# Macaron layer, attention: the squares of Q and K as two float16 parts in place of one float32 operand

**Profile.** How to read it: one execution, slowest core, us unless ns; L and a number is a source line. 1 busy time by engine, 2 the same in 40 slices (tenths; PEclk the granted TensorE clock), 3 DMA queues, 4 the chain that set the end, 5 groups by cost and what they waited for, 6 DMA issues and landing times.

```text
span 748.7 us, 15276 instructions
## 1 busy us (share of the span) xinstructions
PE 706.1 (94%) x5773; PEld 542.1 (72%) x5773; DVE 515.2 (69%) x1154; ACT 375.3 (50%) x583; POOL 305.2 (41%) x264
## 2 busy tenths in 40 slices
PE   6859999999999998999999999976999999999995
PEld 3336887887887883787778777844778778878874
DVE  7665677686686654568777876565677766766862
ACT  2516356357347434455565556430744653663560
POOL 5244467567566521011011100034065765765642
PEclk9958999999999999999999999987999999999998
DMA  9919943433331008021022101112315124322000
GB/s 302 263 34 365 301 125 97 146 114 98 121 105 34 30 29 280 29 86 58 29 86 84 56 28 58 58 56 65 135 61 165 57 92 142 98 92 91 8 2 1
DMA packets 52128, 76.46 MB, mean 102 GB/s; under 512 B 6174, under 2 KB 44388, under 8 KB 51752
## 3 DMA queue, kind: packets, MB, share of 16 engines
q1 hardware_dynamic: 44392, 62.25, 25.6%
q0 software_dynamic: 7680, 13.46, 5.7%
HBM read 60.16 MB, written 27.33 MB: 117 GB/s over the span
## 4 chain that ended last, share of the span: by engine, by line
PE 80%; DVE 9%; issue 3%; ACT 3%; DMA 2%; POOL 1%; POOLq 0%; SPq 0%; DVEq 0%; ACTq 0%
PE ps L1032 28%; PE ps L1043 19%; PE ps L862 15%; PE ps L1048 9%; PE ps L1013 2%; PE ps L1126 2%; PE ps L892 1%; PE ps L883 1%; DMA xe<-tok,slot_id 1%; DVE r_st L1360 1%; ACT r_xn_both L736 1%; PE ps L1155 1%; DVE rows L1694 1%; DVE a_st L1596 1%; DVE rows_first L1681 1%
## 5 line engine op out<-in xcount | busy, mean ns | idle before, releaser
L1530 DVE TENSOR_TENSOR arena<-r_xn_both,arena 128x640 f16<-128x640 f32 x128 | 120.0, 940 | 81.0 <-ACT r_xn_both L771 80.8
L771 ACT ACTIVATE arena<-ps,b_cols 128x640 f16<-128x640 f32 x128 | 101.7, 795 | 76.3 <-PE ps L1032 45.6
L601 POOL DMA_INDIRECT xe<-tok,slot_id x80 | 102.6, 1283 | 52.4 <-issue 52.4
L1032 PE MATMUL ps<-xT_hi,w_hi 128*128 128x320 f16 x512 | 111.4, 299 | 0.1
L1032 PE MATMUL ps<-xT_hi,w_lo 128*128 128x320 f16 x512 | 111.3, 299 | 0.0
L1032 PE MATMUL ps<-xT_lo,w_hi 128*128 128x320 f16 x512 | 111.3, 299 | 0.0
L771 ACT ACTIVATE r_xn_both<-ps,b_cols 128x640 f32<-128x640 f32 x128 | 101.0, 789 | 0.0
L610 POOL TENSOR_SCALAR w_hi<-w_sb 128x1024 f16<-128x1024 f32 x32 | 89.2, 2818 | 0.3
L758 ACT CAST xT_hi<-ps 128x512 f16<-128x512 f32 (+1 forms) x48 | 23.1, 517 | 131.5 <-PE ps L1013 131.5
L1043 PE MATMUL ps<-w_hi,arena 128*128 128x256 f16 x640 | 80.4, 273 | 0.1
L1048 PE MATMUL ps<-w_hi,arena 128*128 128x256 f16 x640 | 80.3, 273 | 0.0
(11 more groups left out here) (223 smaller groups left out, 1282.6 us busy)
## 6 DMA issues: line engine op xcount, KB each, us to landing
w_sb<-in_L_ffn_w_dram SPq DMA_DIRECT2D x32, 1024.0 KB, 6.0
tok<-rows_first SPq DMA_DIRECT2D x2, 2064.0 KB, 11.9
tok<-rows SPq DMA_DIRECT2D x8, 516.0 KB, 3.4
rows_first<-in_L_attn_x_dram SPq DMA_DIRECT2D x8, 512.0 KB, 8.1
out_dram<-rows SPq DMA_DIRECT2D x8, 512.0 KB, 3.0
x<-x_rows SPq DMA_DIRECT2D x7, 512.0 KB, 3.9
b_sb<-in_L_ffn_b_dram SPq DMA_DIRECT2D x2, 1024.0 KB, 6.5
xe<-tok,slot_id POOLq DMA_INDIRECT x80, 4.7
```

The lines of the kernel that those rows point to most:

```text
L601: pool.indirect_dma_start(xe[n % 2][:, s, :], None, tok[ph], bass.IndirectOffsetOnAxis(ap=slot_id[:, e * NS + s:e * NS + s + 1], axis=0), ...
L771: nc.scalar.activation(dst.rearrange("p (a t) -> p a t", a=2), ps[:, b:b + 2, 0:HALF], ACT.Relu, scale=H_SCALE / W_SCALE, bias=b1_cols[:, ...
L1032: mm = nc.tensor.matmul(ps[:, b + a, 0:HALF], w_part[:, k, m * P:(m + 1) * P], x_part[:, k, a * HALF:(a + 1) * HALF], start=(k == 0 and i ...
L1530: nc.vector.tensor_tensor(hT_lo[:, m, :], h_full[:, m % 2, :], hT_hi[:, m, :], ALU.subtract).then_inc(s_hlo, 1)
```

**Starting point.**

- median of 3 runs: 751.26 us (749.74 to 751.68)
- the profiled execution: 750.4 us, span 748.7 us
- mean granted clock: 0.972
- TensorE (PE) busy: 706.1 us (94%)
- VectorE (DVE) busy: 515.2 us (69%)
- ScalarE (ACT) busy: 375.3 us (50%)
- chain that ended last: PE 80%, DVE 9%, issue 3%, ACT 3%

**Computes.**

```python
def _feature_map(x, R):                      # x: Q or K by head, HEAD_DIM = 16
    x = x / math.sqrt(HEAD_DIM)
    proj = jnp.einsum('bhnd,dm->bhnm', x, R)
    sq_norm = jnp.sum(x * x, axis=-1, keepdims=True)
    return jnp.exp(proj - 0.5 * sq_norm)
q_prime, k_prime = _feature_map(q, R), _feature_map(k, R)
kv = jnp.einsum('bhnd,bhne->bhde', k_prime, v)
z = 1.0 / (jnp.sum(q_prime, axis=-1) + 1e-08)
out = jnp.einsum('bhnd,bhde,bhn->bhne', q_prime, kv, z)
...
return out @ Wo.T + bo
```

**Change tried.** ScalarE's Square writes the squares scaled by 1/16 (`SQ_SCALE` is 4, and both the scale and the bias are divided by it). ScalarE then casts them to float16 (`sq_hi`, two instructions of 128x1024), and VectorE writes what is left, also in float16 (`sq_lo`, two instructions). TensorE makes two float16 products with a float16 `minus_half_h` in place of the float32 one. V's evacuation and the statistics of batch n+2 go behind the shift of the routed rows on VectorE. Some semaphores are merged.

```diff
@@ scalar
-                nc.scalar.activation(qk2[:, c, :], ps[:, 4 + c, :], ACT.Square, scale=1.0 / W_SCALE,
+                nc.scalar.activation(qk2[:, c, :], ps[:, 4 + c, :], ACT.Square, scale=1.0 / (SQ_SCALE * W_SCALE),
                                      bias=qk_bias[:, c:c + 1]).then_inc(s_qk2, 1)
+            def squares_high(n, r):
+                for i in range(0, 2):
+                    at = slice(KD * i, KD * (i + 1))
+                    act.wait_ge(s_qk2, 2 * KD * (n + 1))
+                    if r >= 1:
+                        act.wait_ge(s_fps, 2 * KD * n)
+                    nc.scalar.copy(sq_hi[:, at, :], qk2[:, at, :]).then_inc(s_sqhi, 1)
...
                 if early:
                     heads_in(n, r, 3)
+                    squares_high(n, r)
@@ tensor
                         if c == 0:
                             pe.wait_ge(s_qk, 2 * KD * (n + 1))
-                            pe.wait_ge(s_qk2, 2 * KD * (n + 1))
+                            pe.wait_ge(s_sqlo, 2 * n + 1)
                         product(ps[:, 4 + c, :], [(r_hi[:, :], qk_hi[:, c, :]), (r_hi[:, :], qk_lo[:, c, :]),
-                                                  (r_lo[:, :], qk_hi[:, c, :]),
-                                                  (minus_half_head[:, :], qk2[:, c, :])]).then_inc(s_fps, 1)
+                                                  (r_lo[:, :], qk_hi[:, c, :]), (minus_half_h[:, :], sq_hi[:, c, :]),
+                                                  (minus_half_h[:, :], sq_lo[:, c, :])]).then_inc(s_fps, 1)
+                    pe.wait_ge(s_sqlo, 2 * (n + 1))
                     for j in range(NJ):
                         for m in range(KD):
...
-                                          (qk_lo[:, c, at], r_hi[:, :]), (qk2[:, c, at], minus_half_head[:, :])])
+                                          (qk_lo[:, c, at], r_hi[:, :]), (sq_hi[:, c, at], minus_half_h[:, :]),
+                                          (sq_lo[:, c, at], minus_half_h[:, :])])
@@ vector
+            def squares_low(n, r, i):
+                at = slice(KD * i, KD * (i + 1))
+                dve.wait_ge(s_sqhi, 2 * n + i + 1)
+                nc.vector.tensor_tensor(sq_lo[:, at, :], qk2[:, at, :], sq_hi[:, at, :],
+                                        ALU.subtract).then_inc(s_sqlo, 1)
...
                 if early:
                     heads_low(n, r, 3)
+                    squares_low(n, r, 0)
                     if r >= 2:
                         dve.wait_ge(s_x2, 2 * (n - 1))
                     nc.vector.tensor_tensor(xb[r % 2][:, :, :], x1[r % 2][:, :, :],
                                             bo_sb[:, :, :].to_broadcast([P, NJ, D]), ALU.add).then_inc(s_xb, 1)
-                    dve.wait_ge(s_vps, n + 1)
...
                 if r < NBAT - 1:
                     norm_shift(n + 1, hn, r + 1)
                 if late:
...
                     route_stats(b, hb, rb)
+                if early:
+                    squares_low(n, r, 1)
+                if late:
+                    route_shift(b, hb, rb)
+                if early:
+                    values(n, r)
                 if r < NBAT - 2:
                     norm_stats(n + 2, h + 1, r + 2)
-                if late:
-                    route_shift(b, hb, rb)
```

More of the change, by code:

```diff
@@ L27 @@
 R_SCALE = 16.0
+SQ_SCALE = 4.0
 def macaron_kernel(nc, x, Wq, bq, Wk, bk, Wv, bv, Wo, bo, R, wg, w1, b1, w2, b2, out):
@@ L69, in macaron_kernel @@
         minus_half_head = sb("minus_half_head", [P, P])
+        minus_half_h = sb("minus_half_h", [P, P], F16)
         rank_i = sb("rank_i", [P, E], I32)
@@ L180, in macaron_kernel @@
         qk2 = in_arena(0, 2 * KD)
+        sq_hi = in_arena(2 * KD, KD).rearrange("p k t -> p (k t)").bitcast(F16).rearrange("p (k t) -> p k t", k=2 * KD)
+        sq_lo = xs[:, :, :].rearrange("p s d -> p (s d)").bitcast(F16)[:, 0:2 * KD * SEQ].rearrange(
+            "p (k t) -> p k t", k=2 * KD)
         o_tok = in_arena(3 * KD, KD).rearrange("p k t -> p (k t)")
@@ L229, in macaron_kernel @@
         s_const = sem("s_const")
-        s_lanes = sem("s_lanes")
         s_heads = sem("s_heads")
@@ L286, in macaron_kernel @@
         s_fsum = sem("s_fsum")
-        s_wg_in = sem("s_wg_in")
         s_fexperts = sem("s_fexperts")
@@ L310, in macaron_kernel @@
         s_tok = sem2("s_tok")
-        s_xe_zero = sem("s_xe_zero")
         s_bias_pe = sem("s_bias_pe")
@@ L352, in macaron_kernel @@
         s_qk2 = sem("s_qk2")
+        s_sqhi = sem("s_sqhi")
+        s_sqlo = sem("s_sqlo")
         s_qkhi = sem("s_qkhi")
@@ L560, in _ @@
             pool.wait_ge(s_const, N_CONST)
-            pool.tensor_copy(lane[:, :], lane_i[:, :]).then_inc(s_lanes, 1)
-            pool.tensor_copy(full[:, :], full_i[:, :]).then_inc(s_lanes, 1)
+            pool.tensor_copy(lane[:, :], lane_i[:, :]).then_inc(s_const, 1)
+            pool.tensor_copy(full[:, :], full_i[:, :]).then_inc(s_const, 1)
             def first_rstd(n):
@@ L586, in _ @@
                              .to_broadcast([P, KD, NH])).then_inc(s_heads, 1)
-            pool.tensor_scalar(minus_half_head[:, :], same_head[:, :], -0.5 * W_SCALE * R_SCALE, None, ALU.mult).then_inc(s_heads, 1)
+            pool.tensor_scalar(minus_half_head[:, :], same_head[:, :], -0.5 * SQ_SCALE * SQ_SCALE * W_SCALE * R_SCALE, None, ALU.mult).then_inc(s_heads, 1)
+            pool.tensor_scalar(minus_half_h[:, :], same_head[:, :], -0.5 * SQ_SCALE * SQ_SCALE * W_SCALE * R_SCALE, None, ALU.mult).then_inc(s_heads, 1)
             def route_rstd(n, h, r):
@@ L627, in slots_out @@
                         gather(n + 2, s)
-            pool.wait_ge(s_xe_zero, 2)
+            pool.wait_ge(s_zero, 3)
             pool.wait_ge(s_tok_first, 32)
@@ L711, in _ @@
             act.wait_ge(s_const, N_CONST)
-            act.wait_ge(s_lanes, 2)
+            act.wait_ge(s_const, N_CONST + 2)
             for n in range(HB + 1):
@@ L724, in _ @@
             nc.scalar.mul(b1_cols[:, :], ps[:, 1, 0:E * FM], H_SCALE).then_inc(s_bias, 1)
-            nc.scalar.mul(qk_bias[:, :], ps[:, 1, E * FM:E * FM + 2 * KD], QSCALE).then_inc(s_bias, 1)
+            nc.scalar.mul(qk_bias[:, :], ps[:, 1, E * FM:E * FM + 2 * KD], QSCALE / SQ_SCALE).then_inc(s_bias, 1)
             nc.scalar.mul(qk_bias_up[:, :], ps[:, 1, E * FM:E * FM + 2 * KD], w_scale(0)).then_inc(s_bias, 1)
@@ L873, in _ @@
             product(ps[:, F_SUM, 0:E], [(ones[:, :], wg_sb[:, k, :]) for k in range(KD)]).then_inc(s_fsum, 1)
-            pe.wait_ge(s_wg_in, 1)
+            pe.wait_ge(s_rzero, 3)
             def first_T(n):
@@ L986, in counts @@
                 if r == 0:
-                    pe.wait_ge(s_zero, 1)
+                    pe.wait_ge(s_zero, 3)
                 else:
@@ L1206, in _ @@
                 mm.then_inc(s_wT_pe, 1)
-            pe.wait_ge(s_heads, 4)
+            pe.wait_ge(s_heads, 5)
             pe.wait_ge(s_wT, 4)
@@ L1230, in _ @@
             for i in range(2):
-                dve.memset(xe[i][:, :, :], 0.0).then_inc(s_xe_zero, 1)
+                dve.memset(xe[i][:, :, :], 0.0).then_inc(s_zero, 1)
             dve.memset(wg_in[:, :, :], 0.0).then_inc(s_rzero, 1)
@@ L1235, in _ @@
             dve.wait_ge(s_rzero, 2)
-            nc.vector.tensor_copy(wg_in[:, :, (HB - 1) * E:HB * E], wg_sb[:, :, :]).then_inc(s_wg_in, 1)
+            nc.vector.tensor_copy(wg_in[:, :, (HB - 1) * E:HB * E], wg_sb[:, :, :]).then_inc(s_rzero, 1)
             def first_stats(n):
@@ L1307, in first_place @@
                 dve.wait_ge(s_fstep, step + F_DL + 5)
-                dve.wait_ge(s_lanes, 2)
+                dve.wait_ge(s_const, N_CONST + 2)
                 nc.vector.tensor_tensor(f_ge, f_pos[:, :, :, None].to_broadcast([P, HB, NJ, NS + 1]),
@@ L1418, in route_seen @@
                 else:
-                    dve.wait_ge(s_zero, 1)
+                    dve.wait_ge(s_zero, 3)
                 nc.vector.tensor_tensor(nxt[:, 0, :], seen[:, 0, :], r_sumj[:, :], ALU.add).then_inc(s_rseen, 1)
@@ L1618, in heads_low, with values @@
                                                in1=qk_hi[:, c, :], op0=ALU.add, op1=ALU.subtract).then_inc(s_qk, 1)
+            def squares_low(n, r, i):
[3 more added lines that the diff above has]
+                                        ALU.subtract).then_inc(s_sqlo, 1)
+            def values(n, r):
+                dve.wait_ge(s_vps, n + 1)
+                if r >= 2:
+                    dve.wait_ge(s_kvps, n - 1)
+                nc.vector.scalar_tensor_tensor(out=vt[r % 2][:, :, :], in0=tok_banks(2), scalar=1.0 / W_SCALE,
+                                               in1=bv_sb[:, :, :].to_broadcast([P, NJ, D]),
+                                               op0=ALU.mult, op1=ALU.add).then_inc(s_v, 1)
             def attend(n, h, r):
```

**Estimate beforehand.** TensorE was taken to bound the attention stage at 24.9 us an iteration, with three other chains ending almost together with it. 751.3 + 6 x 0.3 - 1 (first batch) = 752.1 us; predicted 752.0, between 747.0 and 757.0.

**After the run.** New time over old: 1.0176, so slower.

The changed kernel takes 763.66 us (763.16 to 765.5, 4 runs), beside 750.52 us for the kernel before in the same comparison. The ratio is 1.0176, with an interval of 1.0158 to 1.0193: 13.1 us slower. The forecast was 752.0 us, with 757.0 us as its upper bound.

A forecast was written before the change was run, and what follows sets the result against it.

The forecast's parts named there:

- The products get cheaper: TensorE's products on the squares: a Q column tile 1.51 to about 1.08 us, a K block 0.45 to 0.28, saving 2.2 us a batch.
- The wait ahead of K: TensorE could start K at 401.2 us but stalls 2.9 us, until VectorE's second half of the low squares ends near 404.1.
- K's products behind the wait, at full clock (2.2 us): After the stall, K's products on TensorE take 2.2 us, ending at 406.4; 1.75 us of transposes follow, to 408.1.
- way to a slower kernel: Clock falls in each batch's 3 us stall; K's products and transposes run at up to half rate: about 760 us; slower 0.31.
- Nothing else gets longer: VectorE's chain to the second half: only 0.3 us added, by waiting for ScalarE's cast; no added time named for GpSimd.
- The saving has nowhere to go: In batches 1 to 6 the stall uses up TensorE's saving; an iteration changes by 0 to +0.5 us, say +0.3.

**Why the prediction was wrong.**

The prediction had the change cost as much as it brings: 752.0 us. It measured 763.66 us, ratio 1.0176 (1.0158 to 1.0193). **The main cause is the second half of the low squares on VectorE, which does harm in two ways: TensorE waits for it ahead of K's products and the clock falls behind that wait, and while the instruction runs it holds GpSimd up.** The fallen clock is the larger part, 7.0 of 13.2 us in the attention. With that instruction and the wait for it left out, and TensorE kept busy with unread products, the kernel took 753.16 us, beside 750.5 us for the kernel before.

- **The products get cheaper: right.** TensorE was to save 2.2 us a batch. Q's float16 products follow each other after 0.22 us, and K's 40 take 2.24 us where the clock is full, as forecast.
- **The wait ahead of K: right.** The forecast put K's start 5.1 us behind Q's and a wait of 2.9 us between them. The trace has K's start 5.06 us behind Q's (431.90 to 436.96), and 2.74 us of idle time.
- **K's products behind the wait, at full clock (2.2 us): the step that failed.** In the first iteration with routed rows, behind 2.63 us of idle time, the clock stayed at 1.00 and K took 2.24 us. In the six others, behind 2.59 to 2.74 us, it fell during K's products, which took 3.47 to 3.87 us in five of them and 3.07 us in the last. With twelve products that nobody reads in the idle stretch, the clock stayed at 1.00, and seven iterations fell from 186.3 to 179.3 us; the whole kernel took 759.54 us. The prediction had the fallen clock as its way to a slower kernel, at about 760 us, outside its range of 747 to 757. It was the likely case. What it costs can be read from K's first product to the product of K's features and V, which opens the next iteration: 5.62 us in each of five iterations, 4.42 us at full clock, so 1.2 us each time. The old kernel's rows, with TensorE idle 0.3 us in an iteration, gave no ground to hold 2.9 us harmless. The page "TensorE: Matmul & The Clock Gate" of the Trainium skill, section "HAM oscillation — how this bites in real kernels", describes a kernel whose pieces of work each wait for a DMA transfer, with the lower clock for the next piece every time. This trace has the same pattern behind a wait for VectorE, with the first products of a piece still at the upper level.
- **Nothing else gets longer: the second step that failed.** The forecast put down nothing for GpSimd, whose addition to the routed rows' variances stands between VectorE's aggregation and shift. This addition on 128x4 elements took 1.09 us in place of 0.20 while VectorE subtracted two operands in SBUF. With VectorE's instruction made but read by nobody the kernel took 760.11 us, without it 753.16 us: 7.0 us, of which 6.2 us lie in the seven iterations. "SBUF — State Buffer" of the Trainium skill, section "Who interferes with whom", says that a VectorE instruction with two SBUF inputs contends with a GpSimd instruction that reads SBUF. The two runs agree, and so does the second half made earlier, away from GpSimd's addition: 200 ns.
- **The saving has nowhere to go: right, but by an exchange that the forecast saw only in part.** Besides TensorE, a chain from the rows' sums over VectorE and ScalarE to K's exponentials ended each old iteration. Without the wait, the hold-up and the low clock, seven iterations took 173.3 us, and 173.2 before, although the products cost 2.2 us less in each. VectorE's new order shortens this chain: with it alone, K's exponentials were ready some 0.9 us before TensorE came to the product that reads them. What remains of the change uses that up. ScalarE's cast and the first half of the low squares put 1.5 us ahead of the sum with bias, V's evacuation takes away 1.1 us, and from the aggregation to the shift it is 1.40 us over GpSimd in place of 1.81 us behind VectorE's statistics.

The account of the seven iterations: 13.2 us more than before, of which 7.0 us go with the clock (186.3 to 179.3) and 6.0 us more with the second half left out (179.3 to 173.3); 0.1 us is left. The 6.0 us can't be shared out between the wait and the hold-up, since either makes most of them alone. With the instruction made but not waited for, seven iterations took 179.5 us, no less than the 179.3 us with the wait. And in the kernel with the wait at full clock, TensorE came to the opening product only 0.26 us before K's exponentials were ready. So without the hold-up that kernel would gain at most 0.26 us an iteration, an estimated 1.8 us in seven, and the wait alone would still cost about 0.7 us an iteration (25.7 less 0.26, beside 24.7 in the kernel before), where the forecast had 0.3. At the low clock K's products end last, and the hold-up is behind them; at full clock it shows. A kernel with the wait but no hold-up wasn't run, so these shares stay estimates.

VectorE's new order is no part of the loss: alone in the old kernel it took 749.54 us, ratio 0.9985 (0.9973 to 0.9997). Nor is it only the place of the second half: made right behind the first, it gave 769.94 us, since VectorE's chain became 1.1 us longer, TensorE then idled ahead of the routed rows' transposes, and the product that opens the iteration ran at the low clock (3.39 in place of 2.05 us).

Not settled: why the FFN behind the attention, with the same instructions, took 1 to 5 us more in these kernels. From the last masking of `kv`, which heads the last iteration, to the end it was 264.6 us before, 266.2 after, and 268.6 with the unread products ahead of K; in the 40 us that begin some 26 us behind that masking the clock was 0.94, 0.88 and 0.84 in these three. It is part of why the kernel with unread products gained only 4.1 us in all beside 7.0 us in the attention.

**What to carry to other kernels.**

Cheaper work on the busiest engine is worth only the distance to the next chain that ends with it, so work out that chain first. If the cheaper form makes the engine wait, price everything behind the wait at both clock levels, up to the next instruction that waits for it, and look whether a short stretch of unread products keeps the clock up. Before an elementwise instruction with two SBUF operands goes onto VectorE, see what GpSimd does at that moment and who waits for it.

**What the runs showed of the hardware that was not expected.**

- Idle stretches of TensorE of 2.63 and 2.59 us had different ends: the clock stayed at 1.00 behind the longer one, in the first iteration with routed rows, and fell to the lower level 1.3 us into the products behind the shorter one, in the last. The length of a wait alone didn't decide it.
- GpSimd's addition of 128x4 elements took 1089 ns in place of 201 beside VectorE's subtraction of 128x1024 (1.19 us) with both operands in SBUF, and 199 to 202 ns beside VectorE's statistics in the kernel before. It began 0.16 us behind the subtraction and ended within 0.1 us of its end.
- Twelve unread products, 2.75 us of TensorE's time in each of seven iterations, made the kernel 4.1 us faster (763.66 to 759.54 us).
